# Trainium2, one core: a three-stage decoder block written anew (host-turned inputs, scores in four row groups, merged projections, one table of PSUM banks)

**Trace summary.** One profiled execution on the slowest core, in us unless ns is written; L12 is line 12 of the kernel. 1 busy time (PEld: TensorE's weight loads), 2 busy tenths in 40 slices (PEclk: granted clock), 3 DMA queues, 4 the chain that ended last, 5 costly groups with the idle time before them and its releaser, 6 DMA issues.

```text
span 205.5 us, 3663 instructions
## 1 busy us (share of the span) xinstructions
PE 171.9 (84%) x1196; PEld 120.6 (59%) x1196; DVE 117.9 (57%) x324; ACT 85.3 (42%) x221; POOL 96.9 (47%) x179
## 2 busy tenths in 40 slices
PE   0799998999999989988767989976986977994970
PEld 0365874666667766757656779753353734873740
DVE  0154549769977867858231016514759587887331
ACT  0127733234353643324442325664263256372332
POOL 8522028667697053436651037407625526167062
PEclk9999979999999999999999999999699999998797
DMA  6999401100000001036366834211000000001102
GB/s 198 311 310 362 141 0 51 53 3 0 2 5 0 3 14 41 27 95 214 113 249 204 278 145 138 86 46 51 26 2 29 0 0 0 0 2 54 51 18 87
DMA packets 16404, 17.50 MB, mean 85 GB/s; under 512 B 3040, under 2 KB 13824, under 8 KB 16384
## 3 DMA queue, kind: packets, MB, share of 16 engines
q1 hardware_dynamic: 11504, 12.75, 19.0%
q10 hardware_dynamic: 4112, 2.41, 4.0%
q0 software_dynamic: 768, 2.10, 3.2%
HBM read 7.82 MB, written 5.77 MB: 66 GB/s over the span
## 4 chain that ended last, share of the span: by engine, by line
PE 63%; DVE 10%; issue 7%; ACT 5%; DMA 5%; POOL 4%; SPq 4%; POOLq 0%; DVEq 0%; ACTq 0%
PE bank L1465 22%; PE bank L1552 7%; PE bank L1698 5%; PE bank L1713 5%; PE bank L1460 5%; PE bank L1788 5%; PE bank L1580 3%; SPq L290 2%; DMA x_sb<-in_x 2%; PE bank L1806 2%; DMA xs_d<-h,pos 1%; DMA xs<-xs_d 1%; POOL probs L507 1%; PE bank L1600 1%; PE bank L1574 1%
## 5 line engine op out<-in xcount | busy, mean ns | idle before, releaser
L1465 PE MATMUL bank<-f_w,oT 128*128 128x512 f32 (+4 forms) x80 | 29.8, 522 | 5.7 <-ACT oT L767 3.6
L1465 PEld LDWEIGHTS bank<-f_w,oT 128*128 128x128 f32 x80 | 15.0, 197 | 17.9 <-issue 8.7
L1061 DVE TENSOR_TENSOR probs<-bank,con 128x512 f32<-128x512 f32 x32 | 20.7, 685 | 7.1 <-PE bank L1552 6.9
L393 POOL TENSOR_TENSOR rsin<-qk,rope_tab 128x256 f32<-128x256 f32 x16 | 11.7, 752 | 24.1 <-ACT qk L633 24.1
L1552 PE MATMUL bank<-qx,kT 32*128 32x256 f32 x128 | 18.1, 400 | 1.1 <-ACT ctxT L679 0.9
L1465 PE MATMUL bank<-w_qk,xT 128*128 128x512 f32 x32 | 17.1, 662 | 0.6 <-DVE xT L983 0.6
L463 POOL DMA_INDIRECT yg<-ys_d,pos x8 | 8.0, 996 | 20.0 <-DMA ys_d<-qkr 18.5
L1698 PE MATMUL bank<-xsT,slot_w 128*128 128x128 f32 x112 | 14.0, 276 | 2.5 <-issue 2.5
L1162 DVE TENSOR_TENSOR rsin<-rcos,bank 128x512 f32<-128x512 f32 (+1 forms) x8 | 5.0, 621 | 19.0 <-ACT rcos L740 16.2
L1552 PEld LDWEIGHTS bank<-qx,kT 32*128 32x128 f32 x128 | 11.1, 184 | 7.3 <-issue 5.7
L1713 PE MATMUL bank<-slot_w,rsin 128*128 128x256 f32 x56 | 13.6, 382 | 2.1 <-DVE rsin L1162 1.7
(11 more groups left out here) (161 smaller groups left out, 385.2 us busy)
## 6 DMA issues: line engine op xcount, KB each, us to landing
slot_w<-ctxT SPq DMA_DIRECT2D x14, 256.0 KB, 2.4
xs_d<-xs SPq DMA_DIRECT2D x2, 896.0 KB, 8.5
xs<-xs_d SPq DMA_DIRECT2D x6, 256.0 KB, 3.3
ys_d<-qkr ACTq DMA_DIRECT2D x6, 256.0 KB, 2.5
x_sb<-in_x SPq DMA_DIRECT2D x4, 256.0 KB, 6.5
ctx_sb<-in_ctx SPq DMA_DIRECT2D x1, 1024.0 KB, 9.9
out<-x_sb SPq DMA_DIRECT2D x8, 128.0 KB, 1.7
con<-shape_constants SPq DMA_DIRECT2D x1, 410.0 KB, 3.7
```

Source lines behind the costliest of these rows:

```text
L393: eng.tensor_tensor(dst[:, :, s, :], src[:, :, 1 - s, :], tab[:, :, s, :], ALU.mult)\
L1061: eng.tensor_tensor(probs[:, i % 2, :, :].rearrange("p (f r h) n -> p f r h n", f=KT, h=2)[:, :, g, :, :], bank[3 + g % 2][:, :].rearrange ...
L1465: last = eng.matmul(dst, lhsT[:, k, :], w[:, k, :], start=(k == 0), stop=(k == KT - 1))
```

**Timings so far.**

| | us |
|---|---|
| median of three runs | 206.4 |
| span of the profiled execution, first to last instruction | 205.5 |
| first matmul starts | 5.92 |
| sorted rows of tiles 0 to 3 are first turned | 92.73 |
| sorted rows of tiles 4 to 7 are first turned | 115.34 |
| last `slots_down` ends | 136.4 |
| last normed row tile ends | 203.4 |

**Task.**

```python
x = _layernorm(x + attention(x, Wq, Wk, Wv, Wo, Wg1, Wg2, norm_weight))
x = _layernorm(x + experts(x, itok, ctx, ctx, ctx))
x = _layernorm(x + ffn(x, conv_w, Wq, Wk, Wv, Wg, router_w, Wout))
...
# attention: 16 heads of 16, chunks of 128 tokens, decay D per head
q, k = rotate(silu(x @ Wq)), rotate(silu(x @ Wk)); v = x @ Wv
scores = einsum(q, k) * D;  o = scores @ v + (q * decay_q) @ S;  S = lam * S + (k * decay_k).T @ v
o = rmsnorm_per_head(o * sigmoid(x @ Wg1 @ Wg2)) * norm_weight @ Wo
# experts: each token goes to one of 4 by its token id
y = (silu(x @ ctx[e].T) * (x @ ctx[e].T)) @ ctx[e].T
# ffn: the sequence axis is the batch axis of 4; conv over 2 steps, causal pairs over the 4 steps
x = silu(x_prev * conv_w[:, 0] + x * conv_w[:, 1])
q = rotate(silu(x @ Wq)); k = rotate(x @ Wk); v = x @ Wv; g = x @ Wg
onehot, masked = route(v, router_w)      # two routes per head, the larger one taken
o = headnorm(tril(q_exp @ k_exp.T) @ v); out = (silu(g) * o) @ Wout
```

**Change tried.** The host lays the inputs out: x comes turned as well as in rows, the experts' matrices come turned, all weights are one array by partition, and the two columns of gate weights come padded. `transpose_x`, `copy_xT`, `turn_expert` and `copy_ctxT` go. Loads are issued in a new order; experts' weights are read from DRAM, and SP's queue stores the experts' results.

`scores` uses four groups of 32 rows at once, with keys masked for every second head in place of queries, and so holds four banks per tile; `mask_scores` takes them in two pieces of 1024. `attend` puts two heads into each group of 32 columns (values padded with zeros), and the state product becomes two full matmuls. In the FFN, keys are turned only by their own step, in weights made ahead by POOL (`turn_keys`), and queries are turned at run time for the steps 1 to 3 of each half (`turn_queries_cos`, `turn_queries_sine`, `turn_queries_add`). The eight banks are given out by one table, and each user waits for what it finds there. Order lists of all engines are new.

```diff
+BANKS = [
+    [("v", 0), ("scores", 0), ("v", 1), ("scores", 2), ("qk", 5), ("scores", 3), ("att", 2), ("scores", 5),
...
+    [("rank", 0), ("scores", 0), ("state", 0), ("scores", 2), ("scores", 3), ("att", 3), ("back", 3),
...
+        def claim(eng, kind, i):
+            for b_, (kind_, i_) in behind.get((kind, i), []):
+                for name, n in freed(kind_, i_, b_ - home[kind_, i_][0]):
+                    if n:
+                        eng.wait_ge(S_(name), n)
+            return place(kind, i)
...
+            load_first_tile()
+            load_tokens_of(0)
+            load_tokens_of(1)
+            load_values_weights()
+            load_output_weights()
+            load_constants()
+            load_ffn()
+            choose(0, 0)
...
+            load_slots(0, 0)
+            load_slots(0, 2)
+            choose(1, 0)
...
+            def spread_qk(i):
...
+                eng.activation(qT[:, i % 3, :, :], two(both[:, 0:D]), ACT.Copy).then_inc(S_("qkT_copied"), 1)
+                for n in range(2):
+                    eng.activation(kTm[:, i % 3, n, :, :], two(both[:, D:2 * D]), ACT.Copy,
+                                   scale=con[:, C_HEAD + n:C_HEAD + n + 1]).then_inc(S_("qkT_copied"), 1)
...
+                for half in range(2):
+                    eng.tensor_tensor(probs[:, i % 2, 2 * half:2 * half + 2, :, :, :].rearrange("p g f m n -> p (g f m) n"),
+                                      place("scores", i)[:, 2 * half:2 * half + 2, :]
+                                      .rearrange("p g (m n) -> p (g m) n", n=P),
+                                      causal.unsqueeze(1).to_broadcast([P, 8, P]), ALU.mult)\
+                       .then_inc(S_("probs"), 1)
...
+            def scores(i):
+
+                dst = claim(eng, "scores", i)
+                eng.wait_ge(S_("qkT_copied"), 3 * (i + 1))
+                for f in range(KT):
+                    for n in range(2):
+                        for g in range(4):
+                            rows_ = slice(32 * g, 32 * g + 32)
+                            a = (2 * f + n) * P
+                            last = eng.matmul(dst[:, g, a:a + P], kTm[rows_, i % 3, n, f, :], qT[rows_, i % 3, f, :],
+                                              start=True, stop=True)
+                last.then_inc(S_("scores_made"), 1)
+
+            def attend(i):
...
+                for f in range(KT):
+                    for n in range(2):
+                        for g in range(4):
+                            last = eng.matmul(dst[32 * g:32 * g + 32, f * P:(f + 1) * P],
+                                              v_sb[:, i % 4, 4 * f + g, n, :], probs[:, i % 2, g, f, n, :],
+                                              start=(n == 0 and not (later and f == 0)),
+                                              stop=(n == 1 and not (later and f == 1)))
...
+                project(dst[:, 0:400], uT[:, j % 3, :, :], f_a).then_inc(S_("fproj_made"), 1)
...
+                project(dst[:, 0:D], uT[:, j % 3, :, :], f_v)
+                wk = f_k[:, j % L - 1, :, :] if j % L else f_k0
+                project(dst[:, D:D + P], uT[:, j % 3, :, :], wk).then_inc(S_("fvk_made"), 1)
...
+                eng.tensor_tensor(heads(fqr[:, j, :], HK), heads(fqg[:, j, 0:P], HK),
+                                  rope2[:, l, 0, :].unsqueeze(1).to_broadcast([P, H, HK]), ALU.mult)\
+                   .then_inc(S_("fq_cosine"), 1)
...
+ITEMS = [(0, 1), (1, 3), (3, 5), (5, 7)]
...
+ROUTES = [(0, 0, 4), (1, 0, 2), (1, 2, 4)]
...
-            def transpose_x(t):
...
-            def turn_expert(n):
```

More of the change, by code:

```diff
@@ L90, in decoder_block @@
+def decoder_block(nc, xt_d, x_d, tok_d, experts, w_d, consts, out):
     stack = ExitStack()
@@ L180, in decoder_block @@
+        x2 = x1
         h2 = h1
[L182 to L191, removed]
@@ L259, in pair, with group_of, normed, done @@
             return l * (l + 1) // 2
+        def group_of(j):
+            return next(g for g, (c, l0, l1) in enumerate(GROUPS) if c == j // L and l0 <= j % L < l1)
+        def normed(n, i):
+            by = i in VECTOR_NORMS[n]
+            return f"ln{n}_done{int(by)}", 1 + sum((t in VECTOR_NORMS[n]) == by for t in range(i))
+        def done(eng, n, i):
+            name, value = normed(n, i)
+            eng.wait_ge(S_(name), value)
+        def finished(g):
+            c, _, l1 = GROUPS[g]
+            return L * c + l1
@@ L1626, in rank_tokens @@
[L1626 to L1653 removed]
+                eng.wait_ge(S_("onehot"), 1)
@@ L1815, in _ @@
+            proj_qk(2)
+            proj_qk(3)
+            turn_qk(0)
             proj_v(0)
[L1816 removed]
+            turn_qk(1)
+            rank_tokens()
+            proj_qk(4)
+            turn_qk(2)
             gate_low(0)
[L1818 to L1820 removed]
+            scores(0)
             proj_gate(0)
[L1822 to L1824 removed]
+            gate_low(1)
+            scores(1)
+            attend(0)
@@ L1903, in _ @@
-            scores(7, 0)
-            attend(6, 0)
-            attend(6, 1)
-            scores(7, 1)
+            attend(5)
+            transpose_on(2)
+            transpose_on(3)
+            turn_qk(6)
+            turn_back(5)
+            project_o(2)
+            project_o(3)
+            turn_qk(7)
+            scores(6)
+            proj_v(6)
+            scores(7)
+            proj_v(7)
+            attend(6)
+            attend(7)
             turn_back(6)
-            attend(7, 0)
+            turn_back(7)
@@ new lines @@
+    x, ctx = g["x"], g["ctx_2048"]
+    tiles = x.reshape(B, 2, P, D).transpose(1, 0, 2, 3).reshape(TILES, P, D)
+    wk = g["L0_ffn_Wk"]
+    turned = wk.reshape(D, H, 2, HK // 2)[:, :, ::-1, :].reshape(D, P)
+    down = _np.zeros((D, 32), _np.float32)
+    down[:, 0:HD] = g["L0_attn_Wg1"]
+    up = _np.zeros((P, D), _np.float32)
+    for b in range(4):
+        up[32 * b:32 * b + HD] = g["L0_attn_Wg2"]
+    first = _np.zeros((D, 400), _np.float32)
+    first[:, 0:P] = g["L0_ffn_Wq"]
+    first[:, P:P + D] = g["L0_ffn_Wg"]
@@ new lines @@
+    router = g["L0_ffn_router_w"].transpose(2, 0, 1).reshape(1, 2 * D)
+    weights = [by_partition(g["L0_attn_Wq"]), by_partition(g["L0_attn_Wk"]), by_partition(g["L0_attn_Wv"]),
+               by_partition(down), up, by_partition(g["L0_attn_Wo"]), g["L0_attn_norm_weight"].reshape(KT, P).T,
+               by_partition(first), by_partition(g["L0_ffn_Wv"]), by_partition(wk), by_partition(turned),
+               by_partition(g["L0_ffn_Wout"]), by_partition(g["L0_ffn_conv_w"]), _np.repeat(router, P, 0)]
@@ new lines @@
+    arrays = {
+        "x_turned": tiles.reshape(TILES, P, KT, P).transpose(3, 0, 2, 1).reshape(P, TILES * KT * P),
+        "x_rows": tiles.transpose(1, 0, 2),
+        "tokens": g["itok_BxS_13_99985"].reshape(B, 2, P).transpose(2, 0, 1),
+        "experts": ctx.transpose(0, 2, 1).reshape(E, KT, P, D).transpose(0, 2, 1, 3),
+        "weights": _np.concatenate(weights, 1),
+        "shape_constants": shape_constants(),
+    }
+    arrays = {name: _np.ascontiguousarray(a) for name, a in arrays.items()}
```

2083 lines of the change are left out of this document (958 added, 1125 removed).

**Outcome.** Run time went down by 16.4%.

The changed kernel took 173.53 us (median of 4 runs, 171.58 to 175.43) against 206.38: a ratio of 0.836, 95% interval 0.831 to 0.842. 171 was forecast, 160 to 186 as the range. The profiled execution is the longest of the four, 175.43 us with a span of 173.4. The four differ in the granted clock of TensorE: its mean was 0.953 in the profiled one and 0.979 in the shortest.

A forecast was written before the change was run, and what follows sets the result against it. VectorE was taken to bound attention after the change, latency the experts' later tiles. Attention 80, latency 12, experts 17 and FFN 59.2 give 168.2 us of span; 2 for hand-overs and 0.9 to the median give 171, range 160 to 186.

The forecast's parts named there:

- Scores: Attention: four row groups at once take 1.06 us a tile instead of 2.12, saving 8.5 us; rival of no gain, 8%.
- The start: First projection begins at 4.5 us, its silu ends at about 8.9; rotations, marking and placing then fill VectorE.
- The scores of tile 0: Attention's first scores wait for the bank of the ranks, free once positions are made, and end at 19.6 us.
- VectorE as the bound of stage A: Attention: VectorE has 65.3 us of work and bounds; TensorE keeps about 63; last residual ends at 80, against 104.7.
- The clock: Rival: TensorE waits more, a third of its 57 us runs at 1.2 GHz, total 186 us; 15%.
- Masks and tables: Attention masks 1.22 us each; eight ScalarE table loads of 1.28 us where four were, about one on the path.
- Stage B: Experts: tiles 0 to 3 turned at 72.5; tiles 4 to 7 12 us after the residual, then 17 to 109.
- Stage C: FFN: VectorE works 46.0 us; with idle time and the end it takes 59.2 us, ends 54 and 67.
- The sum: Whole kernel: 80 + 12 + 17 + 59.2 = 168.2 us of span, plus 2 and 0.9, gives 171.
- the walk: The four order lists stepped through against each other, with 5 us of VectorE waits, putting attention's last residual at 80.
- unseen hand-overs: Whole kernel: 2 us added to the summed span for hand-overs between engines that a walk leaves out.
- Taking turns: Rival in attention: TensorE's 57 us and VectorE's 65 add up instead of overlapping, total 224 us; 4%.

The follow-up runs named there:

- the waiting GpSimd: Changed kernel, with GpSimd making the second rotation table and what follows only after the positions are made: 169.86 us, ratio 0.825.
- the repeat: The changed kernel run once more, unaltered, in one call with the experiments: 173.18 us, ratio 0.834.
- the steady base: Changed kernel with GpSimd waiting for the positions and four unread products ahead of the FFN's third sum of pairs: 169.74 us, ratio 0.821.
- the filled pauses: Changed kernel with unread TensorE products, six ahead of tile 0's scores and nine ahead of the third sum of pairs: 172.78 us, ratio 0.842.
- the two row groups: Scores issued for two row groups at a time: 180.44 us on the changed kernel; 173.18 us against 169.74 on the kernel with steady clock.

**Why the prediction came out as it did.**

- **Scores.** Forecast 1.06 us a tile, measured 1.17 at the full clock. Right. What four groups in one order are worth over two at a time is 0.55 us a tile, less than the 1.06 of the sum; the rest of the gain over the 2.12 of before was there with two, for a reason that no run isolated.
- **The start: the step that failed.** The first projection was to begin at 4.5 and began at 6.00, for its weights. Then "three rotations, the marking and `place_tokens` take 9.9 of the next 10.7 us"; they took 14.6, from 10.42 to 24.98, of which 13.9 up to the positions. Marking, forecast at 2.3, took 4.3 (11.03 to 15.36); placing, forecast at 3.0 with the slots behind the positions, took 5.1. The 3.0 is what it took in the kernel before, where GpSimd stood idle from 27.9 to 31.65:

```profile
29.21 0.56 DVE L1015 TENSOR_TENSOR first<-first,tiles_of 128x2 f32<-128x2 f32 x3
...
31.65 1.86 POOL L393 TENSOR_TENSOR rsin<-qk,rope_tab 128x256 f32<-128x256 f32 x2 [3.75 <-ACT qk L633]
```

That duration was put where GpSimd runs almost all the time. The experiment with the waiting GpSimd shows this for the placing; the marking was not tried, though in the trace its operations fall to 0.19 and less as soon as GpSimd stops at 13.9. The Trainium skill ("SBUF — State Buffer", Who interferes with whom) has the rule: a VectorE instruction with two SBUF inputs contends with a GpSimd instruction that reads SBUF, one with at most one SBUF input outside certain modes does not, and a reduction never does on this chip. The trace agrees in most operations: 0.56 and 0.19 for the same sum of two columns, 0.19 throughout with PSUM, 0.19 for the reduction. The operations with one SBUF input that were slow as well (L1066 at 0.50, L1096 at 0.40) would have to run in one of those modes, which no row shows. And VectorE is not always the one delayed: at 24.90 its rotation took its usual 0.68, and GpSimd's L532, which started 0.01 later, took 1.16, where it takes 0.64 at 27.64.
- **The scores of tile 0** were to end at 19.6 and ended at 26.7. The first silu came 1.5 us late, the positions took 4.6 more than the forecast's 9.3 (its 9.9 less 0.6 for the slots), and the scores ran at half the clock, 1.0 more: 7.1 in all.
- **VectorE as the bound of stage A.** Over 85% was forecast from 20 to 80 us with TensorE under it; it was 84 and 87, and 87 and 86 in the repeat. The experiments on the steady base say that TensorE's us cost more. Its 57 us (63 in the prediction's own list of savings) were counted at the full clock and without the pauses of a start. The number, 80 for the last residual, came out only once GpSimd waited (80.16, by its start); in the changed kernel it was 86.26, and 84.18 in the repeat. The forecast sets 80 beside 104.7, which is the end of the statistics; by ends it was 87.3, 7.3 late.
- **The clock.** As a rival it was to cost 15 us over a third of stage A. It did occur, as forecast from the earlier trace rows, but for some 10 us at the start and 5 in the FFN, and it makes most of the runs' 4.4 us of scatter. Its price at the start can be read from two profiles of the same kernel: with 0.50 and 0.60 in the windows from 25 to 35 the last residual starts at 86.26, with 0.70 and 1.00 at 84.18. The Trainium skill's advice ("TensorE: Matmul & The Clock Gate", Why this matters for your kernels) is to leave no idle gaps between bursts; the windows of the filled pauses agree, at 1.00 where 0.50 and 0.66 stood.
- **Masks and tables.** 1.217 us for a mask, forecast 1.22. Eight table loads of 1.283 us; one ran from 42.27 and the silu behind it started at 43.57, and the other four with work waiting behind them were as close, so nothing is behind them. Removing two changed nothing on the path: "about one on the path" was too much for these two, and the other six were not tried.
- **Stage B.** The rows of tiles 0 to 3 were first turned at 80.06, not 72.5, for the same late start. Then 11.2 us of latency for 12 and 15.5 for 17: both a little better. The sorted loads of tiles 4 to 7 were not held on SyncE's queue; the wait ahead of them there ended with the scatter's landing.
- **Stage C.** 59.2 forecast, 60.4 measured, with 46.36 us of VectorE for 46.0. Right, and with the low clock after 150 inside it.
- **The sum.** At the last residual the walk was 6.3 us behind the trace, at the last product of the experts 4.0 (109 against 113.0), at the end of the span 5.2 (168.2 against 173.4). 2 us of unseen hand-overs covered part of it. The 0.9 for what lies around the span was too small: a run's time is 1.8 to 2.1 over its span here (173.59 and 171.8, 175.43 and 173.4), and 0.9 came of setting a median beside the span of the longest run before. The median run was 1.9 us under the profiled one. So 5.2 - 2 + 1.1 - 1.9 = 2.4 us is what 173.5 lies over the 171.1 of the sum. That 171 came within 1.5% is in part luck: a walk 6 us short was offset by terms that have nothing to do with it.
- **Taking turns** (4%) did not occur as told: with 52 and 50 of 60 us busy, at least 42 lie beside each other. But neither engine alone set stage A.

**What to carry to other kernels.**

Price a small VectorE operation by rows where GpSimd does what it will do there: between SBUF operands 0.19 us became 0.5 to 0.6, and with a PSUM operand it stayed at 0.19. A wait in front of an engine may only show where another engine is late; taking the wait away here moved the pause and, with the copy that it needed, cost 3 us, while making the late engine faster gained about 3. Before weighing an edit against a kernel whose runs differ in clock, fill the pauses: the two row groups that cost 3.4 us read as 7 before that.

**What the hardware showed that was not expected.**

Copying ranks from PSUM to SBUF for the sake of a bank made the operations that read them three times as long (0.57 for 0.19) while GpSimd was running; with GpSimd idle one of them took 0.19 from SBUF too (L1096). Four unread products in one pause, 3.6 us together, held the clock at 1.00 through the last group in the profiled run, and the median did not change.
